# Issuing the item gathers of one group in split and retyped forms, and some rating loads from ScalarE's queue

### What is the reference?

```python
e = item_emb[uv_adjacency]      # (4096, 64, 128), table of 100000 rows, float32
r = rating_emb[ratings]         # 5 rows
p = user_emb[nodes]             # (4096, 128)
x = relu(concatenate([e, r], -1) @ w1 + b1)
x = relu(x @ w2 + b2)
a = relu(concatenate([x, broadcast(p)], -1) @ wa1 + ba1)
a = relu(a @ wa2 + ba2)
attn = softmax((a @ wa3 + ba3)[..., 0], axis=-1)
out = einsum('nk,nkd->nd', attn, x)   # (4096, 128)
```

### What was edited?

In the second group (`g == 1`) the item gathers of the first eight rounds are issued in two parts each, of 64 + 64, 32 + 96, 126 + 2, 113 + 15, 122 + 6, 120 + 8, 112 + 16 and 96 + 32 rows; the second part reads its indices from a tile `idx_rest` of its own, which eight small loads at the start of SyncE's queue fill, and adds to semaphores of its own, for which TensorE waits too. Round 8 adds a bounds check to the gather, round 9 views source and target as bytes, round 10 as 32-bit integers. The sixteen loads of the ratings of the third group (`g == 2`) are issued by ScalarE's queue, four after every fourth round of the second group, in place of SyncE's. The other groups' gathers keep their form.

```diff
+ITEMS = 100000
+FORM_GROUP = 1
+SPLITS = {0: (64, 64), 1: (32, 96), 2: (126, 2), 3: (113, 15), 4: (122, 6), 5: (120, 8),
+          6: (112, 16), 7: (96, 32)}
+R_BOUND, R_BYTES, R_HALFWORDS = 8, 9, 10
...
+        idx_rest = sb("idx_rest", [P, len(SPLITS) * CPT], I32)
+        s_idx_rest = sem("s_idx_rest")
+        s_gather_rest = [sem(f"s_gather_rest{t}") for t in range(len(SPLITS))]
...
             def load_quad(g, q):
                 sp.dma_start(idx[:, q, :], edge_idx[g, q]).then_inc(s_idx[q], 16)
+                if isinstance(g, int) and g == FORM_GROUP + 1:
+                    return
...
             sp.dma_start(ind_f, node_of_edge).then_inc(s_const2, 16)
+            for t, (first, rest) in SPLITS.items():
+                with nc.allow_non_contiguous_dma(reason="indices of part of a chunk"):
+                    sp.dma_start(idx_rest[0:rest, t * CPT:t * CPT + CPT],
+                                 edge_idx[FORM_GROUP, t // QT, first:P,
+                                          (t % QT) * CPT:(t % QT) * CPT + CPT]
+                                 ).then_inc(s_idx_rest, 16)
...
                         col = (r % QT) * CPT + c
-                        gather(gathered[:, slot, c, :], item_emb,
-                               idx[:, r // QT, col:col + 1]).then_inc(s_gather[slot], 16)
+                        index = idx[:, r // QT, col:col + 1]
+                        if isinstance(g, int) and g == FORM_GROUP and r in SPLITS:
+                            first, rest = SPLITS[r]
+                            if r == 0 and c == 0:
+                                pool.wait_ge(s_idx_rest, 16 * len(SPLITS))
+                            gather(gathered[0:first, slot, c, :], item_emb, index[0:first, :]
+                                   ).then_inc(s_gather[slot], 16)
+                            gather(gathered[first:P, slot, c, :], item_emb,
+                                   idx_rest[0:rest, r * CPT + c:r * CPT + c + 1]
+                                   ).then_inc(s_gather_rest[r], 16)
+                        elif isinstance(g, int) and g == FORM_GROUP and r == R_BOUND:
+                            nc.gpsimd.indirect_dma_start(
+                                out=gathered[:, slot, c, :], out_offset=None, in_=item_emb,
+                                in_offset=bass.IndirectOffsetOnAxis(ap=index, axis=0),
+                                bounds_check=ITEMS - 1).then_inc(s_gather[slot], 16)
+                        elif isinstance(g, int) and g == FORM_GROUP and r == R_BYTES:
+                            gather(gathered[:, slot, c, :].bitcast(mybir.dt.uint8),
+                                   item_emb.bitcast(mybir.dt.uint8), index
+                                   ).then_inc(s_gather[slot], 16)
+                        elif isinstance(g, int) and g == FORM_GROUP and r == R_HALFWORDS:
+                            gather(gathered[:, slot, c, :].bitcast(mybir.dt.int32),
+                                   item_emb.bitcast(mybir.dt.int32), index
+                                   ).then_inc(s_gather[slot], 16)
+                        else:
+                            gather(gathered[:, slot, c, :], item_emb, index
+                                   ).then_inc(s_gather[slot], 16)
...
+                    if isinstance(g, int) and g == FORM_GROUP and r % QT == QT - 1:
+                        q = r // QT
+                        for quad in range(QT):
+                            act.dma_start(rate_raw[32 * quad:32 * quad + 2 * RATINGS, q, :],
+                                          ratings[g + 1, q, quad].partition_broadcast(2 * RATINGS)
+                                          ).then_inc(s_rate[q], 16)
...
                         pe.wait_ge(s_gather[slot], uses * (16 * CPT))
+                        if isinstance(g, int) and g == FORM_GROUP and r in SPLITS:
+                            pe.wait_ge(s_gather_rest[r], 16 * CPT)
```

### What does the profiler show before the change?

How to read it: one execution, slowest core, us unless ns; L and a number is a source line. 1 busy time by engine, 2 the same in 40 slices (tenths; PEclk the granted TensorE clock), 3 DMA queues, 4 the chain that set the end, 5 groups by cost and what they waited for, 6 DMA issues and landing times.

```text
span 2657.2 us, 35717 instructions
## 1 busy us (share of the span) xinstructions
PE 2367.4 (89%) x10435; PEld 1560.3 (59%) x10435; DVE 1985.5 (75%) x3357; ACT 1660.7 (62%) x2722; POOL 1975.1 (74%) x2084
## 2 busy tenths in 40 slices
PE   6899898998999999889988999898899889999897
PEld 4655555665555655556655556565566555665564
DVE  4677777777777777777777777777777777777777
ACT  4666666666666666666666666666666666666663
POOL 7777777777777777777777777777777777777772
PEclk9999999999999999999999999999999999999998
DMA  3222222222222222222222222222222222222220
GB/s 97 57 59 56 58 58 58 58 56 59 57 57 57 59 56 57 56 59 58 57 56 59 57 57 57 59 58 58 58 58 56 57 59 57 58 57 59 57 55 20
DMA packets 106543, 153.23 MB, mean 58 GB/s; under 512 B 62696, under 2 KB 67984, under 8 KB 106384
## 3 DMA queue, kind: packets, MB, share of 16 engines
q0 software_dynamic: 66560, 136.45, 20.4%
q1 hardware_dynamic: 39952, 16.40, 2.7%
HBM read 150.58 MB, written 2.10 MB: 57 GB/s over the span
## 4 chain that ended last, share of the span: by engine, by line
POOL 73%; issue 24%; PE 2%; POOLq 1%; DVE 1%; DMA 0%; ACT 0%
POOL gathered L285 72%; POOL user_rows L285 1%; POOLq L300 1%; PE ps_l L548 0%; DVE weighted L458 0%; PE ps_bc L654 0%; PE ps_a L636 0%; PE ps_a L548 0%; DMA gathered<-in_item_emb,idx 0%; POOLq L218 0%; PE ps_lg L618 0%; PE ps_t L587 0%; DVE out_T L477 0%; DMA nidx<-in_node_idx 0%; PE ps_a L638 0%
## 5 line engine op out<-in xcount | busy, mean ns | idle before, releaser
L285 POOL DMA_INDIRECT gathered<-in_item_emb,idx x2048 | 1944.5, 949 | 624.2 <-issue 624.2
L452 DVE TENSOR_TENSOR e_lo<-ps_t,e_hi 128x512 fp32r<-128x512 f32 x512 | 353.6, 691 | 403.9 <-ACT e_hi L341 402.3
L587 PE MATMUL ps_t<-cst,gathered 128*128 128x128 f32 x2048 | 330.3, 284 | 247.7 <-DMA gathered<-in_item_emb,idx 245.5
L484 DVE SCALAR_TENSOR_TENSOR a_lo<-ps_a,a_hi 128x512 fp32r<-128x512 f32 x512 | 354.2, 692 | 232.9 <-ACT a_hi L356 227.9
L636 PE MATMUL ps_a<-x,wa_f 128*128 128x512 f32 x1024 | 522.7, 592 | 0.6 <-DVE a_lo L484 0.6
L341 ACT ACTIVATE e_hi<-ps_t 128x512 fp32r<-128x512 f32 x512 | 307.0, 600 | 338.6 <-PE ps_t L587 338.4
L587 PEld LDWEIGHTS ps_t<-cst,gathered 128*128 128x128 f32 x2048 | 223.7, 141 | 429.0 <-issue 362.2
L352 ACT ACTIVATE x<-ps_l,b_col 128x512 f32<-128x512 f32 x512 | 351.6, 687 | 198.3 <-PE ps_l L548 165.9
L356 ACT ACTIVATE a_hi<-ps_a 128x512 fp32r<-128x512 f32 x512 | 306.1, 598 | 198.6 <-PE ps_a L638 197.2
L638 PE MATMUL ps_a<-ind,user_st 128*128 128x512 f32 x512 | 406.0, 793 | 0.0
L348 ACT ACTIVATE x_hi<-ps_l 128x512 fp32r<-128x512 f32 x512 | 305.2, 596 | 150.1 <-PE ps_l L548 150.1
(11 more groups left out here) (65 smaller groups left out, 2898.0 us busy)
## 6 DMA issues: line engine op xcount, KB each, us to landing
gathered<-in_item_emb,idx POOLq DMA_INDIRECT x2048, 2.5
rate_raw<-in_ratings SPq DMA_DIRECT2D x512, 20.0 KB
idx<-in_edge_idx SPq DMA_DIRECT2D x128, 8.0 KB
x<-in_node_of_edge SPq DMA_DIRECT2D x1, 2048.0 KB, 12.7
out_rows_dram<-out_rows SPq DMA_DIRECT2D x32, 64.0 KB
nidx<-in_node_idx SPq DMA_DIRECT2D x32, 0.5 KB, 2.0
user_rows<-in_user_emb,nidx POOLq DMA_INDIRECT x32, 2.5
w_f<-in_w SPq DMA_DIRECT2D x1, 128.0 KB, 2.2
```

The source lines that it names most:

```text
L285: return nc.gpsimd.indirect_dma_start(out=dst, out_offset=None, in_=table, in_offset=bass.IndirectOffsetOnAxis(ap=index, axis=0))
L452: nc.vector.tensor_tensor(e_lo[:, r % 2, :], ps_t[:], e_hi[:, r % 2, :], ALU.subtract).then_inc(s_e_lo, 1)
L484: nc.vector.scalar_tensor_tensor(a1_lo[:, k, :], ps_a1[:], 0.0, a1_hi[:, k, :], ALU.max, ALU.subtract).then_inc(s_a1_lo, 1)
L587: last = nc.tensor.transpose(ps_t[:, P * c:P * c + P], gathered[:, slot, c, :], ident)
```

### What were the times without the change?

| | |
|---|---|
| median of 2 runs | 2667.24 us (2664.54 to 2669.95) |
| span of the profiled execution | 2657.2 us |
| TensorE busy (PE) | 2367.4 us, 89% |
| VectorE busy (DVE) | 1985.5 us, 75% |
| GpSimd busy (POOL) | 1975.1 us, 74% |
| ScalarE busy (ACT) | 1660.7 us, 62% |
| bytes of the gathers' queue | 136.45 MB, 20.4% of 16 engines' span |

### Did it help?

Change in run time: +1.8%.

The changed kernel took 2719.49 us (2710.58 and 2728.41) against 2667.24 us, ratio 1.0181, 95% interval 1.0136 to 1.0226. Its profiled execution took 2710.58 us with a span of 2708.8 us. Two executions 18 us apart are a weak measure, and their interval leaves open whether the loss exceeds 2%.

What follows compares the result with a forecast made beforehand. The prediction took GpSimd's gather chain to set the end. 32 more gathers, about 38 us, with the other terms at nothing, gave 2667 + 38 = 2705 us, 1.4% slower; range 2686 to 2728 us in 8 cases of 10.

Steps and rivals of the forecast that it cites:

- The bound: GpSimd's gathers, 949 ns plus 305 ns of issue each, set the end; whatever it issues more moves the end as much.
- 32 gathers more at nearly full price, 38 us: Second group's split rounds: 32 more gathers at 1.25 us are 40 us, less a little for smaller parts, about 38 us.
- The case that a gather's time follows its rows: Split gathers: two parts cost only 0.3 us of issue and some setup more; time near 2680 us; no chance given.
- Uneven row counts, 0 in the sum: Split rounds: a gather's cost taken as almost independent of its rows, so no extra time for particular row counts.
- Terms counted as nothing: Bounds check, bytes and integers (12 gathers), eight index loads on SyncE's queue, ScalarE's sixteen issues: no effect on the time.

Runs made afterwards that it cites:

- the other row counts: Changed kernel with its eight split rounds at 97 + 31, 124 + 4, 121 + 7, 119 + 9, 118 + 10, 100 + 28, 61 + 67, 104 + 24 rows: 2718.76 us, one execution.

### Why was the prediction right within its range and missed the uneven parts?

**The main cause.** The kernel became 46.6 us slower (2711.17 us against 2664.57 us, ratio 1.0173, interval 1.0155 to 1.0191) because GpSimd, whose issue of gathers sets the end of the kernel, issued 32 gathers more in one group, each with a fixed cost of about 1.2 us (0.86 us and 0.30 us of issue) even for 2 rows, and because eight of the gathers had row counts that made them longer. With whole gathers put back in those eight rounds, and the loads of the extra index tile, the bounds check, the byte and integer views and ScalarE's loads all kept, the kernel took 2666.34 us, ratio 1.0006 with an interval of 0.9996 to 1.0015. The eight rounds took 41.88 us then, and 87.53 us split; the difference, 45.7 us, is nearly all of the loss (44.8 us by the medians of the two kernels).

**The bound.** The prediction said that what GpSimd issues more moves the end by as much, since its 949 ns gathers with 305 ns of issue each were the chain. That held: after the change GpSimd waited 0.3 us in all for another engine, beside 2.6 us for the first user indices as before. TensorE ran short of data, with a single wait of 12.06 us for the gathers of 113 + 15 rows, but GpSimd did not wait for it, so this did not reach the end.

**32 gathers more at nearly full price, 38 us.** Right on GpSimd's timeline. The estimate took a gather as almost independent of its rows, which holds for counts such as 64 rows (0.90 us) beside 128 (0.94 us), and not for 113 (2.37 us). With the two most uneven pairs replaced by 64 + 64 rows, the eight rounds took 78.88 us, 37.0 us more than whole gathers. By the medians of these two kernels it is 31.0 us (2697.31 against 2666.34 us), and the difference was not explained. The case that a gather's time follows its rows, so that two parts cost about one gather and the time is near 2680 us, fell with the same numbers.

**Uneven row counts, 0 in the sum.** This step missed. The prediction's sum counted nothing for them. They cost 8.65 us together: with 113 + 15 and 122 + 6 rows turned into 64 + 64 the split rounds fell from 87.53 to 78.88 us. A gather of 113 rows took 2.37 us, one of 122 rows 1.68 us, and those of 15 and 6 rows 0.87 and 0.88 us. So 113 rows cost 1.4 us more than 128 (0.94 us) and 122 rows 0.7 us more, while the small parts beside them were as short as any. The durations show how GpSimd's time goes with the counts; why it does was read from no trace. The sum of 38 us fell 8.6 us short of the 46.6 measured, about what this term took.

**How long a gather takes.** The parts follow 0.86 us + 13.4 ns x (rows / largest divisor up to 16). This formula was fixed from 113 and 122 rows, and the medians of ten other counts then came within 0.02 us of it (two single gathers, of 1.45 and 1.64 us, stood apart), for instance 97 rows 2.15 us, 31 and 124 rows 1.26 and 1.28 us, 61 rows 1.66 us. Counts that divide by 16 come out 0.01 to 0.03 us below it (128 rows 0.944 us, 0.97 by the formula), and 8 and 120 rows 0.01 to 0.03 us above it. 121 rows, which 11 divides, took 1.00 us, and 97 rows, a prime count, 2.15 us. 119 rows, 7 x 17, took 1.08 us: the formula gives 1.09 us with the divisor 7 and 0.95 us with 17, so that 17 did not count as one. What on the chip makes the time go with this divisor was not shown.

**Terms counted as nothing.** Right in their effect: with whole gathers and all of these terms kept the time rose by 1.8 us, which is not clear of zero. The forecast had the eight loads of the extra index tile push the second quad's indices (those of rounds 4 to 7) from 13.7 to 17.3 us of the span, at 0.45 us for each load. The indices left at 17.22 us, without delay to the seventeenth gather, but that close hit was luck: the extra loads held SyncE's queue for 5.18 us, 0.65 us each, and the eight loads of the rating rows behind them took 2.82 us where they had taken 4.68 us before. ScalarE's issues took 1.44 to 1.70 us for four loads. A gather with the bounds check took 1.02 us for 0.94 us, one of bytes 0.94 to 1.07 us, one of integers 0.94 us.

**What is left open.** The first measurement, two executions of each kernel, stood at 52 us, and 5.5 us of the difference between its profiles lay outside the group. In the profiled executions the gathers after the eight rounds exceed 0.944 us by 5.1 us in sum (before), 8.9 us (whole gathers), 6.0 us (64 + 64 in place of the uneven pairs), 9.1 us (the other row counts), 11.3 and 12.5 us (the change, twice). The kernel with most uneven gathers is in the middle, so they don't explain it. It looks like variation between executions. A run's span is about 2 us shorter than its time (2708.8 against 2710.58 us). The profiled span of the kernel before, 2657.2 us, is 7 us under its median of 2664.57 us, while the changed kernel's span of 2709.4 us is 2 us under its median, so that the first two profiles show a larger difference than the medians. The version with 64 + 64 rows in place of the uneven pairs took 2697.31 us, some 5 us less than its rounds say. What makes this variation wasn't settled.

### What carries over to other kernels?

Where GpSimd's gathers set the pace, count gathers and not rows: each cost its 1.2 us here even for 2 rows, so a split chunk costs about a whole gather more. Where a gather can't be whole, choose a row count with a large divisor up to 16 (112, 96, 64, or 120 and 126 took 0.90 to 0.99 us), since the prime counts from 31 up (31, 61, 67, 97 and 113) paid about 13.4 ns for every one of their rows. Sixteen small loads moved to ScalarE's queue cost nothing clear of noise (ratio 1.0006, interval 0.9996 to 1.0015, with the other terms beside them), as neither that queue nor SyncE's was the bound; nor did they gain anything.

### What was not expected of the hardware?

- 124 rows and 31 rows take the same time of GpSimd (1.28 and 1.26 us), and 61 rows take longer (1.66 us) than 128 (0.94 us).
- Small parts (the second ones of the changed kernel) still cost 0.85 to 0.92 us, 2 rows (0.88 to 0.92 us) about as much as 64 (0.90 us).
- The gathers of the 113 + 15 round landed 4.6 to 7.3 us after their issue, median 5.9 us, where the kernel's median is 2.5 us. TensorE's wait of 12.06 us ended at 136.12 us, 4.8 us after the last of them started. By an estimate from this and the median of 2.5 us the late landing added some 2 us to a wait that was mostly for GpSimd's issue.
- Single gathers of whole chunks sometimes take about 1.4 us, and often one or two behind them 1.1 to 1.4 us, mostly at the same two places of a group's sequence (at or next to the sixth and the thirty-ninth gather from its start). It happened in a few groups of every trace, and each time costs about 1 us. The longest whole gather is another: the thirteenth item gather of the program, which starts at 19.4 to 19.5 us, took 2.64 to 3.01 us in all six traces, the kernel before among them. What causes either was not tried.
- While TensorE was busy for only 23.62 of 44.70 and 25.89 of 43.00 us, with idle stretches of up to 12 us, its granted clock averaged 0.80 and 0.73 of full speed (0.98 while this group was gathered before). It cost nothing at the end, since GpSimd waited 0.3 us in all for another engine.
